# Layer norm, attention and a ternary feed-forward on eight cores: the order of two input transfers on SyncE's queue

## What was changed

The transfer of weight block 0 is issued before the one of the inputs' second half, not after it. All transfers, their sizes and what waits for them stay as they are.

```diff
             sp.dma_start(x_nat[:, 0], x[0]).then_inc(sem["x_loaded0"], 16)
             sp.dma_start(mem["small"][:, 0:SMALL_A], io["small"][:, 0:SMALL_A]).then_inc(sem["small_a_loaded"], 16)
+            load_raw(0)
             sp.dma_start(x_nat[:, 1], x[1]).then_inc(sem["x_loaded1"], 16)
-            load_raw(0)
             load_raw(1)
             load_raw(2)
             sp.wait_ge(sem["x_loaded0"], 16)
```

## What the kernel has to compute

```python
xn = layernorm(x)                       # x: (32, 256, 128), over the last axis
# attention: q = k = v, 16 heads of 8
q = xn @ wq.T + bq;  qh = q.reshape(16, 32, 256, 8)
attn = softmax(qh @ qh^T / sqrt(128));  a = (attn @ qh).reshape(32, 256, 128) @ wu.T + bu
# feed-forward, weights are -1, 0 or 1, scales per output; width 512
h = silu((xn @ w1.T) * s1) * ((xn @ w2.T) * s2)
h = gelu((h @ h1.T) * t1);  h = gelu((h @ h2.T) * t2)
out = x + a + (h @ w3.T) * s3
```

## Where the time went without the edit

| what | value |
|---|---|
| time, median of 3 runs (lowest to highest) | 93.73 us (93.43 to 93.78) |
| the profiled execution's own time | 94.0 us |
| its span on the slowest core (core 0) | 92.1 us |
| spans of cores 0 to 7 | 92.1, 90.9, 91.6, 91.3, 92.1, 91.3, 91.6, 91.0 us |
| granted TensorE clock of the cores | 0.990 to 1.000 |
| busy, share of core 0's span | TensorE 89%, ScalarE 77%, VectorE 70%, GpSimd 26% |
| transfer of weight block 0 on core 0: issued, landed | 2.11, 8.50 us |
| DMA rate of core 0 from 3 to 4 us, from 4 to 5, from 5 to 6 | 270, 78, 135 GB/s |
| TensorE busy from 19.25 (hidden layers) to 50.0 us | 30.75 of 30.75 us |

### One profiled run, no edit

The page is one execution under the profiler, slowest core; times in us unless marked ns, Lnnn a source line. Parts: engine busy times, 40 slices in busy tenths (PEclk is TensorE's granted clock), DMA queues, the critical chain, the costliest instruction groups (busy, mean ns, idle before and its releaser), DMA issues.

```text
span 92.1 us, 1728 instructions; the slowest of 8 cores (90.9 to 92.1 us)
## 1 busy us (share of the span) xinstructions
PE 81.7 (89%) x630; PEld 55.0 (60%) x630; DVE 64.7 (70%) x139; ACT 70.7 (77%) x100; POOL 23.7 (26%) x34
## 2 busy tenths in 40 slices
PE   3965999989999999999999989789999995989950
PEld 3733887558888888877767665345453543545430
DVE  2379697999678799999444798158798886162730
ACT  6016479999985997765564999999999997999330
POOL 1042679994007899900000000000000000000000
PEclk9999999999999999999999999999999999999995
DMA  2969999300000005545690005500504235400102
GB/s 52 216 131 331 292 334 340 133 0 0 7 0 0 0 6 49 48 38 49 113 384 7 0 0 228 228 0 0 235 25 203 91 143 192 150 0 11 60 14 57
DMA packets 12428, 9.60 MB, mean 104 GB/s; under 512 B 8832, under 2 KB 9984, under 8 KB 12160
## 3 DMA queue, kind: packets, MB, share of 16 engines
q1 hardware_dynamic: 12416, 9.45, 34.9%
HBM read 4.20 MB, written 0.52 MB: 51 GB/s over the span
## 4 chain that ended last, share of the span: by engine, by line
PE 46%; ACT 31%; issue 8%; DMA 7%; DVE 4%; SPq 1%; POOL 0%; ACTq 0%
PE bank L704 31%; ACT probs L576 27%; DMA raw<-in_weights 7%; PE bank L680 4%; DVE up_lo L329 2%; PE bank L718 2%; PE bank L748 2%; PE bank L661 2%; DVE hf L322 2%; ACT probs L540 2%; ACT L505 1%; PE bank L770 1%; PE bank L794 1%; PE bank L650 1%; PE bank L789 0%
## 5 line engine op out<-in xcount | busy, mean ns | idle before, releaser
L576 ACT ACTIVATE probs<-bank,shift 128x1024 f32<-128x1024 f32 x32 | 32.4, 1155 | 0.8 <-PE bank L748 0.7
L770 PE MATMUL bank<-probs,hf 128*32 128x256 f32 x256 | 17.2, 385 | 0.1
L558 ACT ACTIVATE bank<-bank,small 128x512 f32<-128x512 f32 x16 | 10.6, 660 | 7.0 <-PE bank L704 7.0
L704 PE MATMUL bank<-up_hi,w_hi 128*128 128x512 f32 x32 | 13.0, 406 | 0.3 <-DVE up_lo L329 0.3
L704 PE MATMUL bank<-mid_hi,w_hi 128*128 128x512 f32 x32 | 12.9, 403 | 0.0
L704 PE MATMUL bank<-up_lo,w_hi 128*128 128x512 f32 x32 | 12.5, 391 | 0.0
L704 PE MATMUL bank<-mid_lo,w_hi 128*128 128x512 f32 x32 | 12.5, 390 | 0.0
L770 PEld LDWEIGHTS bank<-probs,hf 128*32 128x32 f32 x256 | 6.9, 109 | 5.2 <-ACT probs L576 0.6
L396 DVE STREAM_TRANSPOSE rows<-q_parts 128x256 f32<-128x256 f32 x16 | 9.3, 664 | 0.0
L341 DVE TENSOR_TENSOR up_lo<-bank,up_hi 128x512 fp32r<-128x512 f32 x8 | 5.4, 681 | 3.4 <-ACT up_hi L567 3.3
L404 DVE STREAM_TRANSPOSE o_tok<-bank 128x512 f32<-128x512 f32 x8 | 5.7, 708 | 3.0 <-PE bank L770 3.0
(11 more groups left out here) (85 smaller groups left out, 132.3 us busy)
## 6 DMA issues: line engine op xcount, KB each, us to landing
raw<-in_weights SPq DMA_DIRECT2D x2, 1024.0 KB, 10.1
mid_hi<-rows SPq DMA_DIRECT2D x4, 512.0 KB, 3.1
xn_hi<-rows SPq DMA_DIRECT2D x2, 512.0 KB, 3.3
xn_lo<-rows SPq DMA_DIRECT2D x2, 512.0 KB, 3.3
rows<-in_x SPq DMA_DIRECT2D x2, 256.0 KB, 4.0
raw<-in_weights SPq DMA_DIRECT2D x2, 256.0 KB, 9.1
y_sum<-in_xT SPq DMA_DIRECT2D x1, 512.0 KB, 9.4
hf<-v_flat SPq DMA_DIRECT2D x16, 32.0 KB, 2.5
```

The lines of the kernel that those rows point to most:

```text
L558: nc.scalar.activation(hidden_bank(n), hidden_bank(n), ACT.Gelu, scale=scales[:, (2 + layer) * KB + b:(2 + layer) * KB + b + 1]).then_inc( ...
L576: nc.scalar.activation(probs[:, n % E_RING, half].rearrange("p g m -> p (g m)"), score_slot(2 * n + half).rearrange("p g n -> p (g n)"), A ...
L704: last = nc.tensor.matmul(hidden_bank(n), w_hi[:, at + i * HID:at + i * HID + P], h[:, u, i], start=(i == 0 and part == 0), stop=(i == KB ...
L770: last = nc.tensor.matmul(out, weighted(s, h, c, g), probs[:, n % E_RING, g // 2, g % 2, c * POS:(c + 1) * POS], start=(c == 0), stop=(c = ...
```

## A guess before measuring

The prediction took the first 9 us to matter, where the up layer waits for rounded weights, xn_hi and xn_lo. It summed -0.45 (weights), +0.45 (xn_lo) and some 0.1 (latest inputs), predicting 93.9 us, range 93.3 to 94.6.

## On the chip

New time over old: 1.006, so slower.

| | before | after |
|---|---|---|
| time, median of 20 runs (lowest to highest) | 93.87 us (93.29 to 94.46) | 94.41 us (93.83 to 100.32) |
| ratio to before, 95% interval | | 1.006 (1.0035 to 1.0084) |
| profiled execution: its time, span of its slowest core | 94.0, 92.1 us (core 0) | 94.61, 92.7 us (core 4) |

What follows compares the result with a forecast made beforehand.

Steps and rivals of the forecast that it cites:

- the terms -0.45, +0.45 and +0.1: First 9 us: -0.45 us for earlier weights, +0.45 for later xn_lo, some 0.1 for whichever core gets the latest inputs.
- The price falls on `xn_lo`, through the late inputs.: VectorE, up layer: late inputs' statistics stand ahead of xn_lo, which moves by 0.4 us to about 9.55.
- The inputs land 0.9 us later: Inputs' second half: issued 0.42 us later, behind 128 KB more costing 0.5 us, landing near 7.45 instead of 6.55.
- On core 0 gain and loss cancel.: Core 0's first up product: high products possible from about 8.5 us, low ones at 9.6 instead of 9.58.
- The weights give 0.45 us back.: Core 0's start: one transfer fewer ahead takes weight block 0 off the chain of waits, -0.45 us.
- Core 4 has nothing to gain, and no loss of its own in the sum.: Core 4's first up product: as slow as core 0, it already waited for xn_lo and not for weights.
- A delay there is not given back.: First up product: delays pass to the first hidden products, behind which TensorE is nearly full, so nothing is recovered.
- The other way out: Core 0: inputs land inside 0.5 us slack, block 0 comes 1.5 us sooner, 0.4 us is kept; time 93.3 us.

Runs made afterwards that it cites:

- empty issue slot: Against the kernel before: an extra 512-byte transfer issued ahead of the inputs' second half, in the old order; 94.05 us beside 93.75, ratio 1.0029 (0.9998 to 1.0059).

## Afterwards

### Why the time fell into the predicted range: the right path, but too small a loss

The main cause, shown: the second half of the inputs lands later (mean over the cores of one execution 6.17 us before, 7.31 after), and its statistics stand ahead of `xn_lo` in VectorE's program. `xn_lo` is the low part of the first half's normalised inputs, and TensorE waits for it in the middle of the first up product. With the wait for these inputs taken out from in front of the statistics, and every transfer left in the new order, the kernel took 93.73 us beside 93.75 for the kernel before, ratio 1.0003 (0.9979 to 1.0027), where the change itself measured 1.006 (1.0035 to 1.0084).

The prediction was 93.9 us, range 93.3 to 94.6, most likely within 0.5% of before; 94.41 was measured, 0.6% more than before. That is inside the range, 0.2 us under its upper end, but in the outcome "slower by over 0.5%", which had been given 0.32 and not the largest chance. Two figures did not fit from the start: the terms -0.45, +0.45 and +0.1 on 93.73 give 93.83 and not 93.9, and over 20 runs the kernel before took 93.87, so that 93.9 is in effect a forecast of no change. Point by point:

- **The price falls on `xn_lo`, through the late inputs.** Right. On core 4, the slowest after the change, TensorE sat idle for 0.84 us before the low products until `xn_lo` was there (0.09 before the change), and on core 0 for 0.59 us.
- **The inputs land 0.9 us later, 0.42 for the issue and 0.5 for 128 KB at 270 GB/s.** Too small: the mean moved by 1.14 us. Two more executions with the same two orders, both without the inputs' wait, give 5.88 and 7.47, a step of 1.59. The issue came 0.47 us later (1.64 to 2.11), much as forecast; the time from issue to landing grew by 0.67 us (4.53 to 5.20) instead of 0.5. With only an extra transfer of 512 bytes ahead of the inputs the mean was 6.51, 0.34 later than before, which hardly exceeds the 0.29 between two executions of one order. The 270 GB/s were those from 3 to 4 us. After the change weight block 0 landed at 5.3 to 6.5 us, and from 4 to 6 us the eight cores moved 143 to 231 GB/s, 172 in the mean; an estimate from that, 131,072 bytes at 172 GB/s, is 0.76 us. Low rates of this stretch, 78 and 135 GB/s, stood in the table of before. But the estimate does not carry over: a second 128 KB block ahead delayed the inputs by no more than its issue.
- **On core 0 gain and loss cancel.** Wrong. The high products started 0.46 us sooner, as forecast, but the low ones at 9.85 and not at 9.6, because `xn_lo` moved by 0.62 us and not by 0.4. The hidden layers came 0.38 us later there.
- **The weights give 0.45 us back.** This term was read from one core of one execution. On the other seven cores the first product followed `xn_hi`; in an execution in the old order without the inputs' wait it did so on all eight, and in one with an empty issue slot ahead three of eight waited for the weights. Without the inputs' wait, old and new order both measured 1.0003 of before: the earlier block was worth nothing that could be measured.
- **Core 4 has nothing to gain, and no loss of its own in the sum.** The first part was right. The second was given no reason: the sum had 0.1 us for whichever core gets the latest inputs. On core 4 they had landed at 5.35 us in the execution before, 1.92 us ahead of their statistics; they landed at 7.9 after, and core 4 became the slowest at 92.7. Which core lands late changes from execution to execution, so the typical loss should have been charged to any core. This term was the furthest off: averaged over 27 executions before and 16 after, the mean span rose from 91.23 to 91.83, and that of the slowest core from 91.87 to 92.56.
- **A delay there is not given back.** Right. On core 4 it is 0.69 us at the statistics, 0.70 at the low products, 0.72 where the hidden layers run without a gap, 0.6 at the end.
- **The other way out: the inputs land inside their 0.5 us of slack, and the time is 93.3.** It did not come about. On core 0 they landed 1.16 us later (6.55 to 7.71). Even with the wait for them taken out, the new order took 93.73 us beside 93.75.

The Trainium skill, "DMA: Bandwidth & Descriptors", section "Queues, rings and completion order", states that each DMA engine takes a queue's descriptors in the order of the ring. The traces agree as far as they go: of the two transfers that changed places, the one issued first landed first on all eight cores, before the change (inputs 5.35 to 7.04 us, weight block 0 6.7 to 8.5) and after it (weight block 0 5.3 to 6.5, inputs 7.0 to 7.9).

Still open: why the rate is low from 4 to 6 us, and why a second block ahead moved the landing by only 0.40 us after the first had moved it by 1.14. One profiled execution of each kernel, with a spread of more than a microsecond between cores, can't tell. Whether the empty slot alone costs time is open too, at 1.0029 (0.9998 to 1.0059). That `xn_lo` and not half 1's own chain passes the delay on is read from the idle times and from the chain of waits, not from a run that parts the two.

### What to carry to other kernels

Before a transfer is moved ahead, look at what the one behind it feeds: the slack is from its landing to its first reader, and what stands behind that reader in the same engine's program pays for all that goes beyond. Read the landing and the wait on every core, since a wait that one core shows in one execution may be no cost of the kernel, and a landing that is early on one core may be late there the next time. Do not price the bytes at the best rate nearby: here 270 GB/s gave 0.5 us for a block that delayed the next landing by 0.67 beyond its later issue. What price would have been right is not shown, since a second block of the same size added nothing beyond its issue.

### What the runs showed of the hardware

- Identical programs on eight cores saw the same 256 KB land over a stretch of 1.7 us before the change (5.35 to 7.04), and the core that was last changed between the executions (core 7 before, core 4 after, core 5 with the empty slot). The mean over the cores differed by 0.29 us between two executions with the same order of transfers (6.17 and 5.88).
- The rate dips early in the kernel and comes back: on core 0 before the change 270 GB/s from 3 to 4 us, 107 from 4 to 6, 311 from 7 to 8 and 342 from 8 to 9. From 4 to 6 us the eight cores had 96 to 166 GB/s.
- A transfer of 512 bytes took SyncE 0.33 us to issue on four cores and 0.42 us on the other four, and weight block 0, 128 KB, 0.42 to 0.43 us. With the small one ahead, the next landing was 0.34 us later in the mean, little more than the difference between two executions of one order.
